# New sequences of steps on every engine: image 0 further ahead of image 1

## The diff under test

Only the table ORDER changes: the same steps stand in it in a new sequence, on all five engines. Steps of image 0 stand earlier and steps of image 1 later than before, by one or a few places. The parts of SyncE and GpSimd are left out here.

```diff
--- before.py
+++ after.py
@@ -45,47 +45,47 @@
 
 ORDER = {
...
     "PE": """
-        xn/0 xn/1 landmarks/0 K/0 v/0 landmarks/1 N.0/0 v/1 N.1/0 K/1 N.0/1 NT.0/0 N.1/1 NT.1/0 sums/0 NT.0/1
-        N_values/0 NT.1/1 w/0 sums/1 N_values/1 Y0/0 w/1 turn_weights/0 square.0/0 L.0/0 cube.0/0 Y0/1
-        fold_back/0 square.1/0 square.0/1 fold_projections/0 cube.1/0 cube.0/1 L.0/1 square.1/1 square.2/0
-        cube.1/1 cube.2/0 LT.0/0 square.2/1 square.3/0 L.1/0 cube.2/1 cube.3/0 LT.0/1 square.4/0 square.3/1
-        L.1/1 cube.3/1 cube.4/0 LT.1/0 square.4/1 square.5/0 L_sums/0 cube.5/0 cube.4/1 L_values/0 LT.1/1 proj/0
-        square.5/1 f/0 cube.5/1 L_sums/1 L_values/1 norm/0 fold_late/0 conv/0 proj/1 res/0 x2T/0 f/1 delta/0
-        bc/0 norm/1 conv/1 x2T/1 b.0/0 res/1 duT/0 b.7/0 bc/1 delta/1 drive.1/0 duT/1 sum.0/0 b.0/1 drive.2/0
-        b.7/1 sum.1/0 drive.1/1 drive.3/0 sum.0/1 drive.2/1 drive.4/0 sum.2/0 drive.3/1 sum.1/1 drive.5/0
-        drive.4/1 sum.3/0 drive.6/0 sum.2/1 drive.5/1 sum.4/0 sum.5/0 sum.3/1 sum.4/1 drive.6/1 sum.6/0 skip/0
-        sum.5/1 turn_y/0 sum.7/0 skip/1 sum.6/1 out/0 turn_y/1 sum.7/1 g/0 out/1 g/1
+        xn/0 landmarks/0 xn/1 K/0 v/0 landmarks/1 N.0/0 v/1 N.1/0 K/1 N.0/1 NT.0/0 NT.1/0 N.1/1 N_values/0
+        sums/0 w/0 NT.0/1 NT.1/1 Y0/0 sums/1 N_values/1 square.0/0 w/1 turn_weights/0 L.0/0 cube.0/0 Y0/1
+        square.1/0 fold_back/0 square.0/1 cube.1/0 fold_projections/0 cube.0/1 square.2/0 L.0/1 square.1/1
+        cube.2/0 LT.0/0 cube.1/1 square.3/0 L.1/0 square.2/1 cube.3/0 LT.0/1 cube.2/1 square.4/0 L.1/1 cube.4/0
+        LT.1/0 square.3/1 square.5/0 cube.3/1 L_sums/0 cube.5/0 square.4/1 L_values/0 cube.4/1 proj/0 f/0 LT.1/1
+        square.5/1 x2T/0 L_sums/1 cube.5/1 norm/0 fold_late/0 conv/0 res/0 L_values/1 proj/1 f/1 delta/0 bc/0
+        x2T/1 norm/1 conv/1 res/1 duT/0 b.0/0 bc/1 delta/1 drive.1/0 sum.0/0 b.0/1 drive.2/0 b.7/1 duT/1 b.7/0
+        sum.1/0 drive.3/0 drive.1/1 sum.2/0 drive.4/0 drive.2/1 sum.0/1 drive.5/0 sum.3/0 drive.3/1 drive.6/0
+        sum.1/1 drive.4/1 sum.4/0 sum.5/0 sum.2/1 drive.5/1 sum.6/0 sum.3/1 sum.4/1 drive.6/1 sum.5/1 skip/0
+        turn_y/0 sum.7/0 skip/1 sum.6/1 out/0 turn_y/1 sum.7/1 g/0 out/1 g/1
     """,
     "ACT": """
-        rstd0/0 rstd0/1 xn/0 landmarks/0 q/0 xn/1 v/0 landmarks/1 K_exp/0 v/1 q/1 N.0/0 N.1/0 NT.0/0 K_exp/1
-        N.0/1 NT.1/0 N.1/1 NT.0/1 w/0 NT.1/1 w/1 Yc.0/0 Sx.0/0 turn_weights/0 fold_back/0 Yc.1/0 Sx.1/0 Sx.0/1
-        Yc.0/1 fold_projections/0 L_sub.0/0 Yc.1/1 Sx.1/1 Sx.2/0 Yc.2/0 LT.0/0 Sx.2/1 Yc.3/0 Sx.3/0 Yc.2/1
-        L_sub.0/1 LT.0/1 Sx.4/0 Yc.3/1 Sx.3/1 L_sub.1/0 Yc.4/0 LT.1/0 Sx.4/1 Sx.5/0 Yc.5/0 Yc.4/1 L_sums/0
-        L_sub.1/1 Yc.5/1 proj/0 Sx.5/1 LT.1/1 stats/0 L_sums/1 norm/0 fold_late/0 conv/0 v_gate/0 res/0 proj/1
-        res_gate/0 x2T/0 delta/0 stats/1 soft/0 bc/0 norm/1 diag.3/0 decay.0/0 x2T/1 conv/1 v_gate/1 res/1
-        decay.1/0 res_gate/1 bc/1 delta/1 duT/0 soft/1 diag.4/0 diag.1/1 decay.0/1 duT/1 decay.2/0 decay.1/1
-        diag.2/1 decay.3/0 decay.2/1 decay.4/0 diag.3/1 diag.5/0 diag.4/1 decay.3/1 diag.6/0 decay.5/0 decay.4/1
-        diag.5/1 decay.6/0 decay.5/1 decay.7/0 diag.6/1 decay.6/1 decay.7/1 yT/0 yT/1 out/0 out/1
+        rstd0/0 rstd0/1 xn/0 landmarks/0 xn/1 v/0 q/0 K_exp/0 landmarks/1 q/1 v/1 N.0/0 N.1/0 K_exp/1 NT.0/0
+        NT.1/0 N.0/1 w/0 N.1/1 NT.0/1 NT.1/1 w/1 Yc.0/0 Sx.0/0 turn_weights/0 Yc.0/1 Sx.1/0 Yc.1/0 fold_back/0
+        Sx.0/1 fold_projections/0 Sx.2/0 Yc.2/0 Yc.1/1 L_sub.0/0 Sx.1/1 LT.0/0 L_sub.0/1 Yc.3/0 Sx.3/0 Sx.2/1
+        Yc.2/1 Yc.4/0 LT.0/1 L_sub.1/0 Sx.4/0 Yc.5/0 LT.1/0 Sx.3/1 Yc.3/1 Sx.5/0 L_sub.1/1 L_sums/0 Yc.4/1
+        Sx.4/1 proj/0 Yc.5/1 LT.1/1 Sx.5/1 stats/0 L_sums/1 x2T/0 norm/0 fold_late/0 conv/0 res/0 v_gate/0
+        res_gate/0 proj/1 delta/0 stats/1 soft/0 x2T/1 bc/0 norm/1 decay.0/0 diag.3/0 conv/1 res/1 v_gate/1
+        decay.1/0 duT/0 res_gate/1 bc/1 diag.1/1 delta/1 diag.4/0 soft/1 decay.2/0 diag.2/1 decay.0/1 decay.3/0
+        duT/1 decay.1/1 diag.5/0 decay.4/0 decay.5/0 decay.2/1 decay.3/1 diag.3/1 diag.6/0 diag.4/1 decay.6/0
+        diag.5/1 decay.4/1 decay.5/1 decay.7/0 decay.6/1 diag.6/1 yT/0 decay.7/1 yT/1 out/0 out/1
     """,
...
     "DVE": """
-        x/0 x/1 xn/0 xn/1 pool/0 landmarks/0 pool/1 K/0 landmarks/1 K_sum/0 N.0/0 N.1/0 K/1 N.0/1 NT.0/0 N.1/1
-        NT.1/0 K_sum/1 sums/0 NT.0/1 NT.1/1 w/0 Y0/0 w/1 sums/1 S.0/0 L.0/0 cube.0/0 Y0/1 S.1/0 S.0/1 L_sub.0/0
-        cube.0/1 cube.1/0 S.1/1 S.2/0 L.0/1 cube.1/1 cube.2/0 L_sub.0/1 S.2/1 S.3/0 L.1/0 cube.3/0 cube.2/1
-        L_sub.1/0 S.3/1 S.4/0 L.1/1 cube.3/1 cube.4/0 L_sub.1/1 S.5/0 S.4/1 cube.5/0 L_sums/0 L_values/0
-        cube.4/1 proj/0 S.5/1 ffn1/0 stats/0 cube.5/1 norm/0 L_sums/1 conv/0 L_values/1 cut_v/0 proj/1 u/0
-        cut_res/0 ffn1/1 stats/1 sres/0 delta/0 norm/1 soft/0 conv/1 bc/0 cut_v/1 drive.0/0 u/1 cut_res/1
-        scan.0/0 sres/1 delta/1 bc/1 soft/1 scan.1/0 drive.0/1 scan.0/1 scan.2/0 scan.1/1 scan.3/0 scan.2/1
-        scan.4/0 scan.3/1 scan.5/0 scan.4/1 scan.6/0 drive.7/0 scan.5/1 scan.7/0 scan.6/1 drive.7/1 scan.7/1
-        gated/0 hc.7/1 out/0 gated/1 ffn2/0 out/1 ffn2/1
+        x/0 xn/0 x/1 pool/0 xn/1 landmarks/0 pool/1 K/0 landmarks/1 K_sum/0 N.0/0 N.1/0 K/1 N.0/1 NT.0/0 NT.1/0
+        N.1/1 K_sum/1 sums/0 w/0 NT.0/1 NT.1/1 Y0/0 sums/1 w/1 S.0/0 cube.0/0 Y0/1 S.1/0 L.0/0 S.0/1 cube.1/0
+        cube.0/1 L_sub.0/0 S.2/0 L.0/1 S.1/1 cube.2/0 L_sub.0/1 cube.1/1 S.3/0 L.1/0 S.2/1 cube.3/0 L_sub.1/0
+        cube.2/1 S.4/0 L.1/1 cube.4/0 S.3/1 L_sub.1/1 S.5/0 cube.3/1 cube.5/0 S.4/1 L_sums/0 L_values/0 cube.4/1
+        proj/0 ffn1/0 stats/0 S.5/1 norm/0 cube.5/1 L_sums/1 conv/0 cut_v/0 L_values/1 cut_res/0 u/0 proj/1
+        ffn1/1 stats/1 delta/0 norm/1 soft/0 conv/1 sres/0 cut_v/1 bc/0 cut_res/1 u/1 drive.0/0 scan.0/0 sres/1
+        bc/1 delta/1 scan.1/0 soft/1 drive.0/1 scan.2/0 scan.0/1 scan.3/0 scan.1/1 scan.4/0 scan.2/1 scan.5/0
+        scan.3/1 scan.6/0 scan.4/1 drive.7/0 scan.5/1 scan.7/0 scan.6/1 drive.7/1 scan.7/1 gated/0 hc.7/1 out/0
+        gated/1 ffn2/0 out/1 ffn2/1
     """,
 }
```

More of the change, by code:

```diff
@@ L47 @@
     "SP": """
-        write_c/0 read_c.0/0 read_c.2/0 read_c.1/0 write_c/1 read_c.4/0 read_c.0/1 read_c.3/0 read_c.1/1
-        read_c.5/0 read_c.2/1 read_c.6/0 read_c.3/1 read_c.5/1 read_c.6/1 read_c.4/1 read_c.7/1 read_c.7/0
+        write_c/0 read_c.0/0 read_c.3/0 read_c.1/0 write_c/1 read_c.0/1 read_c.1/1 read_c.3/1 read_c.2/0
+        read_c.5/0 read_c.2/1 read_c.4/0 read_c.6/1 read_c.6/0 read_c.5/1 read_c.4/1 read_c.7/0 read_c.7/1
     """,
     "PE": """
-        xn/0 xn/1 landmarks/0 K/0 v/0 landmarks/1 N.0/0 v/1 N.1/0 K/1 N.0/1 NT.0/0 N.1/1 NT.1/0 sums/0 NT.0/1
@@ L73 @@
+        duT/1 decay.1/1 diag.5/0 decay.4/0 decay.5/0 decay.2/1 decay.3/1 diag.3/1 diag.6/0 diag.4/1 decay.6/0
+        diag.5/1 decay.4/1 decay.5/1 decay.7/0 decay.6/1 diag.6/1 yT/0 decay.7/1 yT/1 out/0 out/1
     """,
     "POOL": """
-        K_sum/0 landmarks/0 mamba_weights/0 K_sum/1 pickers/0 G.0/0 landmarks/1 G.1/0 G.0/1 G.1/1 G.2/0 G.3/0
-        G.2/1 G.3/1 G.4/0 G.5/0 G.4/1 G.5/1 ffn1/0 diag.1/0 ffn1/1 diag.2/0 scan.0/0 scan.1/0 scan.0/1 scan.2/0
-        scan.1/1 scan.3/0 scan.2/1 scan.4/0 scan.3/1 scan.5/0 scan.4/1 scan.6/0 scan.5/1 scan.7/0 scan.6/1
+        K_sum/0 landmarks/0 pickers/0 mamba_weights/0 K_sum/1 landmarks/1 G.0/0 G.1/0 G.0/1 G.2/0 G.1/1 G.3/0
@@ L78 @@
+        G.2/1 G.4/0 G.3/1 G.5/0 G.4/1 G.5/1 ffn1/1 ffn1/0 diag.1/0 diag.2/0 scan.0/0 scan.1/0 scan.2/0 scan.0/1
+        scan.3/0 scan.1/1 scan.4/0 scan.2/1 scan.5/0 scan.3/1 scan.6/0 scan.4/1 scan.5/1 scan.7/0 scan.6/1
     """,
     "DVE": """
-        x/0 x/1 xn/0 xn/1 pool/0 landmarks/0 pool/1 K/0 landmarks/1 K_sum/0 N.0/0 N.1/0 K/1 N.0/1 NT.0/0 N.1/1
-        NT.1/0 K_sum/1 sums/0 NT.0/1 NT.1/1 w/0 Y0/0 w/1 sums/1 S.0/0 L.0/0 cube.0/0 Y0/1 S.1/0 S.0/1 L_sub.0/0
-        cube.0/1 cube.1/0 S.1/1 S.2/0 L.0/1 cube.1/1 cube.2/0 L_sub.0/1 S.2/1 S.3/0 L.1/0 cube.3/0 cube.2/1
```

## The program it belongs to

```python
def _iterative_inv(K, n_iter=6):
    V = K.swapaxes(-1, -2) / denom
    for _ in range(n_iter):
        KV = K @ V
        V = 0.25 * V @ (13.0 * I - KV @ (15.0 * I - KV @ (7.0 * I - KV)))
    return V
...
y = softmax(q @ k_l.T) @ (_iterative_inv(softmax(q_l @ k_l.T)) @ (softmax(q_l @ k.T) @ v))
...
def step(state, inp):                 # 256 steps, 16 states per channel
    dA_t, dBu_t, C_t = inp
    state = dA_t * state + dBu_t
    return (state, einsum('bdn,bn->bd', state, C_t))
...
x = x + attention(layernorm(x))
x = x + ffn(layernorm(x))
x = x + mamba(layernorm(x))
x = x + ffn(layernorm(x))
```

## Baseline

| | before |
|---|---|
| median of 3 runs | 145.4 us (145.27 to 147.39) |
| profiled execution, span of the slowest core | 143.9 us |
| spans of the 8 cores | 142.9 to 143.9 us |
| granted TensorE clock, each core's mean | 0.996 to 1.000 |
| TensorE busy | 130.4 us (91%) |
| VectorE busy | 117.2 us (81%) |
| ScalarE busy | 92.2 us (64%) |
| GpSimd busy | 60.8 us (42%) |
| chain that ended last | TensorE 71%, VectorE 18%, ScalarE 3%, issue 3%, DMA 3% |

### Profiler output for the unedited kernel

The page is one execution under the profiler, slowest core; times in us unless marked ns, Lnnn a source line. Parts: engine busy times, 40 slices in busy tenths (PEclk is TensorE's granted clock), DMA queues, the critical chain, the costliest instruction groups (busy, mean ns, idle before and its releaser), DMA issues.

```text
span 143.9 us, 4114 instructions; the slowest of 8 cores (142.9 to 143.9 us)
## 1 busy us (share of the span) xinstructions
PE 130.4 (91%) x1681; PEld 104.3 (72%) x1681; DVE 117.2 (81%) x213; ACT 92.2 (64%) x233; POOL 60.8 (42%) x59
## 2 busy tenths in 40 slices
PE   6689999999999999999889858578999999999991
PEld 2277877869697978795677636456788899999990
DVE  0757998467889897689778999599999999999873
ACT  3244898143647474644379979799999999940301
POOL 8000566114651541300000600606999989997000
PEclk9999999999999999999999999999999999999999
DMA  4798720000000000000000070077625323200011
GB/s 91 115 228 121 107 75 0 5 0 7 5 5 0 5 5 5 5 0 5 0 0 0 12 209 11 5 67 224 145 43 178 68 82 46 100 5 0 0 33 40
DMA packets 8050, 7.37 MB, mean 51 GB/s; under 512 B 2496, under 2 KB 5728, under 8 KB 8032
## 3 DMA queue, kind: packets, MB, share of 16 engines
q1 hardware_dynamic: 7888, 7.05, 22.7%
q10 hardware_dynamic: 144, 0.07, 0.2%
HBM read 6.82 MB, written 0.29 MB: 49 GB/s over the span
## 4 chain that ended last, share of the span: by engine, by line
PE 71%; DVE 18%; ACT 3%; issue 3%; DMA 3%; DVEq 0%; SPq 0%
PE PS L724 11%; PE PS L758 7%; PE PS L544 6%; PE PS L547 4%; DVE arena L1453 3%; PE PS L554 3%; PE PS L595 3%; PE PS L483 3%; PE PS L601 3%; PE PS L493 3%; PE PS L679 3%; DMA xin<-in_L_attn_a_x 3%; PE PS L754 2%; DVE conv L1378 2%; PE PS L415 2%
## 5 line engine op out<-in xcount | busy, mean ns | idle before, releaser
L1176 POOL TENSOR_TENSOR arena<-arena,c_ring 128x1024 f32<-128x1024 f32 x15 | 35.1, 2363 | 15.0 <-DVE arena L1453 14.1
L1453 DVE TENSOR_TENSOR_SCAN arena<-arena,PS 128x1024 f32<-128x1024 f32 x16 | 35.9, 2277 | 0.7 <-PE PS L724 0.6
L1050 ACT ACTIVATE arena<-delta_all,negA 128x255 f32<-128x255 f32 x64 | 26.5, 498 | 0.2 <-DVE arena L1453 0.2
L1149 POOL TENSOR_TENSOR work<-work 128x432 f32<-128x432 f32 (+1 forms) x12 | 11.5, 969 | 26.5 <-DVE work L1286 26.5
L544 PE MATMUL PS<-work 64*64 64x72 f32 x576 | 21.6, 225 | 0.0
L544 PEld LDWEIGHTS PS<-work 64*64 64x64 f32 x576 | 19.3, 133 | 0.1
L724 PE MATMUL PS<-arena 128*128 128x256 f32 x80 | 19.0, 384 | 0.2 <-DVE arena L1453 0.2
L867 ACT ACTIVATE arena<-PS 128x512 f32<-128x512 f32 (+1 forms) x12 | 8.9, 746 | 13.1 <-PE PS L758 6.3
L724 PEld LDWEIGHTS PS<-arena 128*128 128x128 f32 x80 | 14.4, 190 | 3.0 <-issue 1.3
L758 PE MATMUL PS<-tb,arena 128*128 128x128 f32 x112 | 14.1, 273 | 0.2 <-POOL arena L1176 0.2
L758 PEld LDWEIGHTS PS<-tb,arena 128*128 128x128 f32 x112 | 12.8, 141 | 1.3 <-POOL arena L1176 0.4
(11 more groups left out here) (195 smaller groups left out, 275.2 us busy)
## 6 DMA issues: line engine op xcount, KB each, us to landing
c_ring<-c_dram SPq DMA_DIRECT2D x16, 256.0 KB, 4.5
df<-in_dft SPq DMA_DIRECT2D x1, 384.0 KB, 3.5
xin<-in_L_attn_a_x SPq DMA_DIRECT2D x2, 128.0 KB, 3.4
win<-in_L_attn_b_W_in SPq DMA_DIRECT2D x1, 256.0 KB, 6.2
convw_b<-in_L_attn_b_conv_w SPq DMA_DIRECT2D x1, 256.0 KB, 6.1
xT<-in_xT SPq DMA_DIRECT2D x2, 128.0 KB, 2.4
out_x<-m_xn SPq DMA_DIRECT2D x2, 128.0 KB, 1.8
wqkv<-in_L_attn_a_W_attn SPq DMA_DIRECT2D x1, 192.0 KB, 4.2
```

The lines of the kernel that those rows point to most:

```text
L1050: ins = act.activation(dA[b][:, k % 2, d, n, 1:T], delta[b][:, d, 1:T], ACT.Exp, scale=negA[:, d, NQ * k + n:NQ * k + n + 1])
L1149: pool.tensor_tensor(Gz[b][:, 0:LINE, c0:ZC], Gz[b][:, 0:LINE, c0:ZC], Sz[b][:, 0:LINE, c0:ZC], ALU.subtract).then_inc(E["G_ready"][b], 1)
L1176: pool.tensor_tensor(hc[b][:, k % 2].rearrange("p d n t -> p d (n t)"), hst[b][:, k % 2].rearrange("p d n t -> p d (n t)"), c_ring[b][:, k ...
L1453: dve.tensor_tensor_scan(flat(hst[b][:, k % 2]), flat(dA[b][:, k % 2]), flat(driven(b)), 0.0, ALU.mult, ALU.add).then_inc(E["h_ready"][b], 1)
```

## Measured

Change in run time: +5.0%.

| | before | after |
|---|---|---|
| median | 145.34 us (145.13 to 147.39) | 152.55 us (152.23 to 152.85) |
| ratio of the times | 1 | 1.0499 (95%: 1.0472 to 1.0526) |
| profiled span of the slowest core | 143.9 us | 151.0 us |
| spans of the 8 cores | 142.9 to 143.9 us | 148.1 to 151.0 us |
| granted clock, each core's mean | 0.996 to 1.000 | 0.973 to 0.988 |

The kernel became 5% slower. The last line of the table says where: the first scan starts at 86.4 to 87.4 us before and at 86.4 to 87.6 us after, and from the end of the last scan to the end of the span it is 10.7 us in both (143.9 - 133.2 and 151.0 - 140.3 us on the profiled slowest cores, core 4 before and core 2 after). Nearly the whole loss lies between the first and the last scan. The same instructions run on both sides, and yet TensorE and VectorE are busy 4 us more: some instructions got longer.

What follows compares the result with a forecast made beforehand. It took TensorE as full from about 8 to 62 us, and TensorE, VectorE and ScalarE as full in the scan stage. 0.6 + 1.2 - 0.8 = 1.0 us gained, 145.4 to 144.4 us, range 142.3 to 146.6.

Steps and rivals of the forecast that it cites:

- three terms: Start 0.6 us gained, VectorE's idle time before the scan stage 1.2 us gained, wait near its end 0.8 us lost.
- the tail keeps its length: After the closely spaced late scans: step order almost the same, so no change in time was counted there.
- can only fill or open idle time: Whole kernel: no work moves between engines and no instruction changes, so only idle time can change; 1.0 us gained in sum.
- Both terms of the scan stage: On VectorE: 1.2 us won by filling idle time between 90 and 100 us, 0.8 us lost near the end.
- The idle time on VectorE before the scans of image 1: Between 90 and 100 us: scan.1/0 and scan.2/0, now earlier, fill VectorE's idle 1.6 us; 1.2 us won.
- Two scans of image 1 with only one short VectorE step between them: Near the end: scan.4/1 and scan.5/1 have only drive.7/0 between them, so VectorE waits; about 0.8 us lost with handing over.
- The start: Image 0 normalised before image 1's statistics, about 0.7 us sooner than 6.13 us; 0.6 us counted as won.
- The rival that was named: Scan stage: image 1 starts behind one more image 0 scan, ScalarE's decays late; 2.3 us lost, 147.7 us; no separate chance given.

## Review

### Why the prediction was wrong

In this section the scan stage is the time from the start of a core's first scan to the end of its last: 45.7 us on every core before, 49.9 to 53.1 us after. Predicted were 144.4 us (142.3 to 146.6), as a sum of three terms that came from the order on VectorE and TensorE alone; measured were 152.55 us, a ratio of 1.0499.

**The main cause, and the step that failed.** The prediction put the end of the stage and what follows at nothing: "The order of the steps behind that is almost the same, so the tail keeps its length." It had looked at VectorE's order there, and not at SyncE's new sequence, in which the reads of C are issued. In it, the read of C for image 1's unit 6 (of 8 units of the scan, counted from 0) had come to stand ahead of three other reads. It can be issued only when GpSimd has finished image 1's unit 2 (116.4 us), so image 0's unit 6, whose rows were asked for behind it, got them late: five reads issued together landed up to 9.2 us later, GpSimd waited 4.1 us, and behind it TensorE and VectorE. With this one entry moved behind the three reads the changed kernel took 149.36 instead of 152.55 us; with SyncE's new sequence alone the old kernel took 148.76 instead of 145.76 us. This is the largest single part, about 3 us of 7.2. How much of it is the late issue and how much the slow landing stays open.

**Durations were taken as fixed.** The prediction said that the change "can only fill or open idle time", and its sum used each instruction's duration of before. In the new order VectorE's cast of image 1's B and its product du meet a GpSimd product, and are held until that ends: 1.58 instead of 0.28 us and 2.18 instead of 0.69 us. With the read moved and TensorE kept busy with 16 fillers (matmuls whose result nothing uses), the scan stage took 47.7 us on the cores whose clock held, and 45.6 us when GpSimd's two products were also made to wait until the cast and du were done: 2.0 us. The Trainium skill, page "SBUF — State Buffer", section "Who interferes with whom", says that VectorE and GpSimd share a pair of ports as an exclusive lock, and that casts and instructions with two SBUF inputs can meet it. This case's traces agree: both instructions are of that kind, their lengthening ends with the GpSimd product, and it goes when they are kept apart.

**The clock was taken as fixed.** It was 1.00 in this stretch on every core before. The new order left TensorE 0.39 us of work between two idle stretches of 1.39 and 0.67 us, and after that the clock fell to 0.5 (1.2 GHz), on six of the eight cores before 92 us and on the two others by 98 us, behind a later idle stretch of 1.97 us. With the read moved, the stage took 47.7 us on cores where it did no harm and up to 49.8 us where it did, and with the fillers and the added waits 45.6 us on all.

**How the loss divides.** With the one read moved the kernel took 149.36 us. From there the waits on GpSimd alone brought it to 147.94 us, the 16 fillers alone to 148.57 us, and both to 145.60 us: 1.4 and 0.8 us apart, 3.8 us together. The two are bound up, as TensorE idles behind a held instruction and its clock falls behind that. On the slowest cores, repaired in one order, the stage goes from 53.1 to 49.8 us for the read, to 47.7 us for the clock and to 45.6 us for the held instructions. In another order the last two would come out otherwise: with the waits in and no fillers the fallen clock costs up to 48.3 - 45.6 = 2.7 us.

**The terms that were summed.** Both terms of the scan stage were about right, and can be read from the kernel with the read moved, the waits and all fillers. The idle time on VectorE before the scans of image 1 (1.2 us counted as won) was filled: from the first scan to the start of the third it is 10.1 us instead of 11.1 us (core 0), 1.0 us won. Two scans of image 1 with only one short VectorE step between them did cost (0.8 us counted): up to the start of the 13th scan, the second of the two, it is 35.2 us instead of 35.3 us, so 0.9 us is lost again; VectorE waits 1.03 us there. What is left is 0.1 us, a stage of 45.6 us against 45.7 us. The start was right as a mechanism: image 0 is normalised at 5.64 instead of 6.13 us. But the 0.6 us did not last: the landmark products start at 7.57 instead of 8.56 us, image 0's first scores already only 0.5 us sooner (9.48 instead of 9.99 us on TensorE), and the first scan starts at 86.4 to 87.6 us as before. Where in between it is lost was not traced step by step. The kernel with everything repaired takes 145.60 us, ratio 0.9994: there was no gain of 1.0 us to be had.

**The rival that was named**, image 1's scans late behind ScalarE's decays at 147.7 us, is not what happened: no scan of the stage is released by ScalarE, on any core; on the slowest one all of VectorE's 6.7 us of waiting there is for TensorE's drives.

### What to carry to other kernels

When a change reorders work, go through the queue of transfers as well: an issue that waits holds back every issue behind it on the same engine, and the harm shows up later on other engines (here 5 us later on GpSimd and 13 us later on VectorE). Moving work in time also changes what it runs beside: look for pairs of VectorE and GpSimd instructions that now meet, and for new holes on TensorE, as both change the durations that a sum takes for given. And a loss of several parts comes apart by repairing one after the other and reading one stage on every core; cores that by chance lack one of the parts are a control that costs no run. Parts that feed each other have no size of their own: try each repair alone and both together.

### What the runs showed of the hardware

- GpSimd's product with C kept its length (2.35 us) while VectorE's cast beside it went from 0.28 to 1.58 us and du from 0.69 to 2.18 us: all of the delay fell on VectorE, whose instruction had started second in both cases. The trace shows it as a longer instruction, not as idle time before it.
- The granted clock of TensorE fell to 0.50 after short idle stretches (one of 2.57 us), on six cores and not on two others in the same execution of the same program, and a drive of 8 matmuls then took 3.46 instead of 1.97 us. Two idle stretches of 1.53 and 0.49 us with 2.1 us of work between them did not lower it on any core, while 1.39 and 0.67 us with 0.39 us of work between them were followed by a fall on six of eight. Sixteen matmuls on an idle tile brought 147.94 down to 145.60 us.
- Five reads of 256 KB, issued within 2 us behind one late buffer, took up to 9.2 us and, in the other kernel with this sequence, up to 10.1 us; the median read took 4.5 us in the kernel before.
